# The start of a four-layer kernel: which transfers the first layer norms wait for, and where weights made on the chip are made

## The chip, the cores and the metric

The kernel runs on one core of one Trainium2 chip. The metric is the device time of one execution in microseconds (us), as the median over several executions.

## What is computed

The input `x` is 32 sequences of 64 tokens with 128 features, all in float32. Four layers are applied to it. Each layer adds a gated cross attention against a context `ctx_1024` of the same shape, and then a gated feed forward part. Cut to what matters here, the beginning is this:

```python
x = x + jnp.tanh(g_xattn[0]) * _L0_xattn_ref(_layernorm(x), ctx, ctx, mask, Wq, bq, Wk, bk, Wv, bv, Wo, bo)
x = x + jnp.tanh(g_ffn[0])   * _L0_ffn_ref(_layernorm(x), weight, aux_weight1, aux_weight2, bias)
...
def _L0_ffn_ref(x, weight, aux_weight1, aux_weight2, bias):
    h = jnp.einsum('btc,cd->btd', x, weight)
    h = jnp.einsum('btc,cd->btd', h, aux_weight1)
    h = jnp.einsum('btc,cd->btd', h, aux_weight2)
    return jnp.tanh(h + bias)
```

The layers after it end in mixtures of eight experts (layers 1, 2 and 3), to which tokens are routed.

## The kernel before

**Tiling.** Features lie on the 128 partitions. A tile is 4 sequences (256 tokens), and two tiles are a pair of 512 columns; there are `NPAIR = 4` pairs. Even pairs run on stream 0 and odd pairs on stream 1, each stream with its own buffers and four PSUM banks (`SA`, `SB`, `TP`, `OY`). Every engine runs both streams in turns: each stage (`norm_pe`, `heads_pe`, `ff0_pe`, ... and their counterparts `_act`, `_dve`, `_pool`) is a generator whose `yield`s are slots, and `weave` takes one slot of stream 0, then one of stream 1. The order of instructions on an engine is therefore fixed by hand. Three phases follow each other: layer 0 and the attentions of layer 1 (`a1_*`), then experts, then layer 2 (`a2_*`), experts, layer 3 (`a3_*`), experts.

**Inside a pair.** `a1_pe` runs a layer norm (L306 centres the two halves of x by a matmul, L317 takes the mean of the squares, GpSimd's `pow` at L363 the inverse root, L326 spreads it), then `heads_pe` (L438 to L441 project keys and queries, L430 the values, L470 masks, L479 scores, and so on), the next norm, the product with `ff0` at L835, and further stages. On VectorE `a1_dve` first waits for the pair's transfers and makes `maskA` (L1390), then runs the norm, then the heads, whose first instruction is L660 (the heads' keys) and whose first row maximum is L684. On GpSimd `norm_pool` ends with L368, which adds the bias `bog` to x; `heads_pool` scales the later keys (L631).

**Weights made on the chip.** `ff0` is the product of layer 0's three feed forward matrices (`weight`, `aux_weight1`, `aux_weight2`), two 128x128 products (L1820, L1825) with a copy after each on ScalarE (L1845, L1847). `bo` is, for the four attentions with heads, the output bias plus the value bias taken through the output matrix (four one-column products at L1822, four additions at L1886), and `bog` is `bo` times the gates' tanh (L1890). `tmp` and `a12` are parts of stream 0's buffer `otx`.

**The start.** SyncE issues all transfers in this order: constants; x, context, masks and row keys of pair 0; vectors; `w_early` (the matrices of the first three attentions); the three `ff0` matrices; x, context, masks and row keys of pair 1; `w_late` (the last attention's matrices); pairs 2 and 3; the first experts. The vectors, `w_early`, the `ff0` matrices and `w_late` raise one semaphore, `dma_w["front"]`, and TensorE, ScalarE and VectorE wait for all four of them (`FRONT`). TensorE then makes the weights, and only behind that comes the first norm:

```python
pe.wait_ge(dma_w["front"], FRONT)
...
pe.wait_ge(setup_act, 3)
pe.wait_ge(setup_dve, 2)
weave(*(lane_pe(s, c, 0) for s, c in zip(streams, cs)))
```

GpSimd starts its lanes once `bog` is there (`setup_dve` at 3).

Of the kernel before, what the change touches and what calls it, by code (L numbers as in the profile page):

```python
# [9 lines left out]
ALU = mybir.AluOpType  # L10
# [3 lines left out]
P = 128  # L14
# [3 lines left out]
T = BT * SEQ  # L18
NT = NSEQ // BT
W2T = 2 * T  # L20
NE = 8
# [71 lines left out]
def build(nc, fin, iin, consts, vecs, weights, out):  # L93
# [13 lines left out]
    with ExitStack() as ctx:  # L107
# [247 lines left out]
        def norm_pool(s, c, kind, second=False, biased=None):  # L355
            g = nc.gpsimd
            if kind != "rms":
                for _ in range(4 if second else 2):
                    g.wait_ge(*c.next("centred"))
            yield  # L360
            for at in range(0, 2 * PC if kind == "both" else PC, PC):
                g.wait_ge(*c.next("stat"))
                g.tensor_tensor(s.col(1)[:, at:at + PC], s.col(0)[:, at:at + PC], neghalf[:, 0:PC], ALU.pow)\  # L363
                 .then_inc(*c.give("rooted"))
            yield
            if biased is not None:
                x, bias = biased
                g.tensor_scalar(x, x, bias, None, ALU.add).then_inc(*c.give("x_biased"))  # L368
            yield
            if kind == "both":  # L370
                yield
# [50 lines left out]

        def heads_pe(s, c, wq, wk, wv, wo, xq, xkv, mask=None, rope=None, both=False):
            pe = nc.tensor
# [97 lines left out]
            for j in range(ROUNDS + 1):  # L522
# [5 lines left out]
                if j >= 1:  # L528
                    weigh(2 * j - 2)
                else:  # L530
                    if both:
                        pe.wait_ge(*c.next("normed"))
                    values(OY)
                yield
# [99 lines left out]

        def heads_dve(s, c, kbias_col, x, gate=None, inner=None, rope=False):
            dve = nc.vector
# [68 lines left out]

            for j in range(ROUNDS + 1):
                yield from idle(2)
                if j < ROUNDS:
                    maximum(2 * j)
                yield  # L710
                if j < ROUNDS:
                    shifted(2 * j)
                yield
                if j < ROUNDS:
                    maximum(2 * j + 1)
                yield
# [624 lines left out]
        def idle(slots):  # L1341
            for _ in range(slots):
                yield
# [7 lines left out]
        def wait_tile(engine, p):  # L1351
            engine.wait_ge(dma_tile[min(p, 2)], 64 if p < 2 else 64 * (NPAIR - 2))

        def rest_pe(s, c, l, p):
# [3 lines left out]
            if p == NPAIR - 1:  # L1358
                nc.tensor.wait_ge(ranks_taken, NG * l + 1)

        def a1_pe(s, c, p):
            wait_tile(nc.tensor, p)
            yield from norm_pe(s, c, "layer", X(p))
            yield from catch_up(p)
            yield from heads_pe(s, c, Wt("q0"), Wt("k0"), Wt("v0"), Wt("o0"), s.un[:, 0:PT], CTX(p),
                                lambda tile: s.maskA[:, tile, :, :])
            yield from norm_pe(s, c, "layer", X(p), after="x_new", halves=True)
            yield from ff0_pe(s, c)
            yield from norm_pe(s, c, "layer", X(p), after="x_new")
# [6 lines left out]
        def a1_act(s, c, p):  # L1376
            yield from norm_act(s, c, "layer")
            yield from catch_up(p)
            yield from heads_act(s, c, V("bk0"), V("bq0"))
            yield from norm_act(s, c, "layer")  # L1380
            yield from ff0_act(s, c)
# [5 lines left out]

        def a1_dve(s, c, p):
            wait_tile(nc.vector, p)
            nc.vector.tensor_scalar(s.maskA[:, :, :, :].rearrange("p a b k -> p a (b k)"), key_mask(p, IM0), 0.0,  # L1390
                                    FORBID, ALU.is_equal, ALU.mult)
            yield from norm_dve(s, c, "layer")
            yield from catch_up(p)
            yield from heads_dve(s, c, V("bk0"), X(p), gate=tg[:, 0:1])
            yield from norm_dve(s, c, "layer")
# [360 lines left out]

        FRONT = 16 * 4
        tmp = streams[0].otx[:, 0, :]
# [3 lines left out]
        with nc.Block() as block:  # L1762
            @block.sync
            def _(sp):
# [3 lines left out]

                def pair(p):
                    at = dma_tile[min(p, 2)]  # L1770
                    sp.dma_start(halves(X(p)), of_pair(fin, p)[:, :, FX:FX + T]).then_inc(at, 16)
                    sp.dma_start(halves(CTX(p)), of_pair(fin, p)[:, :, FC:FC + T]).then_inc(at, 16)
                    sp.dma_start(masks[:, 2 * p:2 * p + 2, :].bitcast(I32), int_pair(p)[:, :, 0:IM3]).then_inc(at, 16)
                    sp.dma_start(row_keys[:, 2 * p:2 * p + 2, :], int_pair(p)[:, :, IM3:ICOLS]).then_inc(at, 16)
# [15 lines left out]
                sp.dma_start(csb[:, :], consts).then_inc(dma_const, 16)  # L1790
                pair(0)
                sp.dma_start(vsb[:, :], vecs).then_inc(dma_w["front"], 16)
                sp.dma_start(wsb["early"][:, :], weights["early"]).then_inc(dma_w["front"], 16)
                sp.dma_start(tmp[:, 0:3 * P], weights["ff0"]).then_inc(dma_w["front"], 16)
                pair(1)
                sp.dma_start(wsb["late"][:, :], weights["late"]).then_inc(dma_w["front"], 16)
                for p in range(2, NPAIR):
                    pair(p)
                load_experts(0)
# [15 lines left out]
            def _(pe):  # L1815
                cs = [Counts(s.sems) for s in streams]
                SA, SB, OY = streams[1].SA, streams[1].SB, streams[1].OY
                pe.wait_ge(dma_const, 16)
                pe.wait_ge(dma_w["front"], FRONT)
                pe.matmul(SA[:, 0:P], tmp[:, P:2 * P], tmp[:, 2 * P:3 * P], start=True, stop=True).then_inc(setup_pe, 1)  # L1820
                for i, (w, b) in enumerate((("o0", "bv0"), ("o1", "bv1"), ("oa", "bva"), ("o3", "bv3"))):
                    mm = pe.matmul(OY[:, i:i + 1], Wt(w), V(b), start=True, stop=True)  # L1822
                mm.then_inc(setup_pe, 1)
                pe.wait_ge(setup_act, 2)
                pe.matmul(SB[:, 0:P], tmp[:, 0:P], a12, start=True, stop=True).then_inc(setup_pe, 1)  # L1825
                pe.wait_ge(setup_act, 3)
                pe.wait_ge(setup_dve, 2)
                weave(*(lane_pe(s, c, 0) for s, c in zip(streams, cs)))
# [11 lines left out]
            def _(a):  # L1840
                cs = [Counts(s.sems) for s in streams]
                a.wait_ge(dma_w["front"], FRONT)
                a.activation(tg[:, :], V("gx", 0, 8), ACT.Tanh).then_inc(setup_act, 1)
                a.wait_ge(setup_pe, 1)
                a.activation(a12, streams[1].SA[:, 0:P], ACT.Copy).then_inc(setup_act, 1)  # L1845
                a.wait_ge(setup_pe, 3)
                a.activation(ff0[:, :], streams[1].SB[:, 0:P], ACT.Copy).then_inc(setup_act, 1)  # L1847
                for l in range(len(PICKS)):
# [4 lines left out]
            def _(dve):  # L1853
# [24 lines left out]
                for i in range(3):  # L1878
                    dve.tensor_scalar(iota24[:, 8 * i:8 * i + 8], C("iota8"), 8.0 * i, None, ALU.add)
                dve.wait_ge(dma_w["front"], FRONT)  # L1880
                dve.tensor_scalar(cent2[:, :], V("cent", 0, NE), 2.0, None, ALU.mult)
                dve.scalar_tensor_tensor(out=centsq[:, :], in0=V("cent", 0, NE), scalar=-float(P),
                                         in1=V("cent", 0, NE), op0=ALU.mult, op1=ALU.mult)
                dve.wait_ge(setup_pe, 2)
                for i, b in enumerate(("bo0", "bo1", "boa", "bo3")):
                    last = dve.tensor_tensor(bo[:, i:i + 1], streams[1].OY[:, i:i + 1], V(b), ALU.add)  # L1886
                last.then_inc(setup_dve, 1)
                dve.wait_ge(setup_dve, 2)
                dve.wait_ge(setup_act, 1)
                dve.tensor_tensor(bog[:, :], bo[:, :], tg[:, 0:4], ALU.mult).then_inc(setup_dve, 1)  # L1890
                for l in range(len(PICKS)):
# [119 lines left out]
```

## Time and profile before

| what | value |
|---|---|
| median of 3 runs | 1195.5 us (1194.01 to 1198.51) |
| the profiled execution's own time | 1193.89 us |
| its span, first to last instruction | 1192.0 us |
| mean granted TensorE clock | 0.902 |
| TensorE busy | 1018.3 us (85% of the span) |
| VectorE busy | 690.2 us (58%) |
| ScalarE busy | 442.0 us (37%) |
| GpSimd busy | 376.5 us (32%) |

The span lies 1.9 us below the execution's own time. Busy shares are averages over the whole span. The program has 25259 instructions, and the stretch that the change touches directly is the first 66 us or so.

### The profile page before, as it was taken

To read this page: it belongs to the slowest core of one execution; us is meant where nothing else is said; L and a number is where in the kernel's file an instruction comes from. 1 tells how busy PE (TensorE), PEld (TensorE's weight loads), DVE (VectorE), ACT (ScalarE), POOL (GpSimd) and SP (SyncE) were. 2 spreads that over 40 slices of the span, in tenths; PEclk is the share of its full clock that TensorE was granted. 3 is DMA by queue.
4 is the path that set the end of the run, shared out by engine and by line. 5 is a ranking of instruction groups with operands and counts; after the bars stand their busy time and mean duration, and the time that the engine had idled before them with its cause. 6 is when DMAs were issued, how large, how long until landed. Compare 5 with 4: busy or idle time off the path is not lost.

```text
span 1192.0 us, 25259 instructions
## 1 busy us (share of the span) xinstructions
PE 1018.3 (85%) x9782; PEld 853.6 (72%) x9782; DVE 690.2 (58%) x1573; ACT 442.0 (37%) x969; POOL 376.5 (32%) x328
## 2 busy tenths in 40 slices
PE   5988979989699988989896988879699989799794
PEld 4766766767599876867475777747699957767783
DVE  3744657447566738483664757456566646465462
ACT  2643616426243324333251333415233336154230
POOL 1122045220331634412312520240523454353222
PEclk9998979979799989999896989989799989699697
DMA  9200001000342340000000000000122230010132
GB/s 347 60 1 1 2 5 51 1 1 2 97 130 70 84 183 10 14 1 1 1 2 5 28 22 2 1 1 2 32 72 85 64 131 22 1 37 2 45 88 72
DMA packets 54035, 52.95 MB, mean 44 GB/s; under 512 B 6816, under 2 KB 49312, under 8 KB 53024
## 3 DMA queue, kind: packets, MB, share of 16 engines
q1 hardware_dynamic: 48800, 40.85, 10.6%
q0 software_dynamic: 5120, 10.50, 3.0%
q8 instruction: 81, 1.33, 0.5%
q14 instruction: 34, 0.28, 0.1%
HBM read 34.02 MB, written 17.30 MB: 43 GB/s over the span
## 4 chain that ended last, share of the span: by engine, by line
PE 69%; DVE 18%; POOL 5%; issue 4%; DMA 1%; ACT 1%; SPq 1%; DVEq 0%; POOLq 0%
PE bank L1598 13%; PE bank L1610 7%; PE bank L505 6%; PE bank L492 5%; PE bank L306 4%; POOL small L363 3%; PE bank L287 3%; PE bank L479 3%; PE bank L326 3%; DVE probs L1049 3%; PE bank L865 3%; PE bank L317 2%; PE bank L937 2%; DVE mx L684 2%; PE bank L470 2%
## 5 line engine op out<-in xcount | busy, mean ns | idle before, releaser
L363 POOL TENSOR_TENSOR small<-small,neghalf 128x4 f32<-128x4 f32 x56 | 56.2, 1021 | 390.0 <-DVE small L385 258.9
L1598 PE MATMUL bank<-xTs,qx 128*128 128x128 f32 x1160 | 161.7, 288 | 9.5 <-DVE qx L1669 5.7
L1598 PEld LDWEIGHTS bank<-xTs,qx 128*128 128x128 f32 x1160 | 145.5, 199 | 21.7 <-issue 16.2
L1284 POOL DMA_INDIRECT yg<-ybuf,posi x80 | 79.0, 987 | 183.5 <-DMA ybuf<-otx 156.2
L684 DVE TENSOR_REDUCE mx<-bank 128x8 f32<-128x512 f32 x128 | 88.1, 689 | 52.4 <-PE bank L479 50.1
L1610 PE MATMUL bank<-wmoe,otx 128*128 x764 | 106.6, 277 | 4.4 <-DVE otx L1698 3.0
L1258 POOL DMA_INDIRECT xbuf<-rows,posi x80 | 80.6, 1008 | 62.8 <-DVE ebi L1245 35.8
L588 ACT ACTIVATE probs<-probs 128x512 f32<-128x512 f32 x128 | 74.7, 624 | 68.0 <-DVE probs L687 68.0
L1610 PEld LDWEIGHTS bank<-wmoe,otx 128*128 128x128 f32 x764 | 95.3, 192 | 5.9 <-issue 5.7
L584 ACT ACTIVATE probsT<-bank 128x512 f32<-128x512 f32 x128 | 73.2, 597 | 60.9 <-PE bank L492 58.5
L1669 DVE COPY qx<-wmoe 128x512 f32 (+1 forms) x122 | 64.1, 525 | 38.3 <-issue 30.7
L505 PEld LDWEIGHTS bank<-vblk,probsT 128*64 128x64 f32 x2048 | 67.8, 138 | 24.9 <-issue 18.2
L687 DVE TENSOR_TENSOR probs<-bank,mx 128x512 f32<-128x512 f32 x128 | 82.5, 686 | 2.2
L492 PE MATMUL bank<-csb,probs 128*128 128x128 f32 x512 | 76.9, 283 | 5.1 <-ACT probs L588 5.1
L1143 POOL TENSOR_TENSOR probs<-probs,mx 128x512 f32<-128x512 f32 x32 | 38.1, 1210 | 128.1 <-DVE mx L1064 128.1
L505 PE MATMUL bank<-vblk,probsT 128*64 128x18 f32 x2048 | 77.3, 213 | 0.0
L287 PE MATMUL bank<-warm_x,warm_w 128*128 128x224 bf16 x480 | 69.3, 263 | 0.0
L1686 DVE TENSOR_TENSOR otx<-otx,bank 128x384 f32<-128x384 f32 (+1 forms) x76 | 38.1, 502 | 48.8 <-ACT otx L1638 38.9
L1638 ACT ACTIVATE otx<-bank 128x384 f32<-128x384 f32 (+1 forms) x76 | 34.1, 449 | 82.6 <-PE bank L1598 82.6
L344 ACT ACTIVATE probs<-bank 128x256 f32<-128x256 f32 x80 | 30.8, 384 | 90.9 <-PE bank L306 88.9
L326 PE MATMUL bank<-csb,small 128*128 128x128 f32 x224 | 44.7, 352 | 21.6 <-POOL small L363 21.6
L492 PEld LDWEIGHTS bank<-csb,probs 128*128 128x128 f32 x512 | 56.0, 142 | 9.3 <-ACT probs L588 7.2
(265 smaller groups left out, 1975.8 us busy)
## 6 DMA issues: line engine op xcount, KB each, us to landing
ybuf<-otx SPq DMA_DIRECT2D x122, 64.0 KB
xblk<-xbuf SPq DMA_DIRECT2D x26, 256.0 KB
wmoe<-in_w_moe SPq DMA_DIRECT2D x3, 2048.0 KB, 9.4
wmoe<-in_w_moe SPq DMA_DIRECT2D x1, 3072.0 KB, 10.2
xbuf<-otx SPq DMA_DIRECT2D x2, 1472.0 KB, 20.0
wmoe<-in_w_moe SPq DMA_DIRECT2D x1, 1536.0 KB, 14.6
xbuf<-rows,posi POOLq DMA_INDIRECT x80, 2.3
yg<-ybuf,posi POOLq DMA_INDIRECT x80
```

What stands on the lines that cost most here:

```text
L287: nc.tensor.matmul(s.OY[:, 16 * VCOLS:], warm_w[:, :], warm_x[:, :], start=True, stop=True, skip_group_check=True)
L326: mm = pe.transpose(bank[:, i * P:(i + 1) * P], s.col(1)[:, at + i:at + i + 1].to_broadcast([P, P]), C("ident"))
L363: g.tensor_tensor(s.col(1)[:, at:at + PC], s.col(0)[:, at:at + PC], neghalf[:, 0:PC], ALU.pow)\
L492: mm = pe.transpose(TP[:, b * P:(b + 1) * P], s.probs[:, k % 2, b * P:(b + 1) * P], C("ident"))
L505: mm = pe.matmul(OY[b2 * SEQ:(b2 + 1) * SEQ, at:at + VCOLS], s.probsT[:, k % 2, q:q + SEQ], s.vblk[:, BT * tile + 2 * i + b2, 2 * g + hp, ...
L588: a.activation(s.probs[:, k % 2, :], s.probs[:, k % 2, :], ACT.Exp).then_inc(*c.give("exped"))
L684: link(c, dve.tensor_reduce(s.mx[:, k % 2, :], by_head((s.SA, s.SB)[k % 2][:, :]), AX.X, ALU.max))
L687: dve.tensor_tensor(by_head(s.probs[:, k % 2, :]), by_head((s.SA, s.SB)[k % 2][:, :]), s.mx[:, k % 2, :].unsqueeze(2).to_broadcast([P, 8, ...
L1258: nc.gpsimd.indirect_dma_start(xbuf[g].ap(), bass.IndirectOffsetOnAxis(ap=posi[g][:, k * GS + i:k * GS + i + 1], axis=0), rows[g][:, i, :] ...
L1284: nc.gpsimd.indirect_dma_start(yg[:, p % 2, k, i, :], None, ybuf[g].ap(), bass.IndirectOffsetOnAxis(ap=posi[g][:, j:j + 1], axis=0)).then_ ...
L1598: mm = pe.matmul(U[half][:, ch * P:(ch + 1) * P], w[:, 0:P], xTs[:, na % 3, :], start=True, stop=True)
L1610: mm = pe.matmul(YB[:, 0:P], aT[:, na % 3, ch * P:(ch + 1) * P], wmoe[:, bass.ds(e * (H * P) + at, P)], start=(ch == 0), stop=(ch == H - 1))
```

## The change

What an engine waits for before its first norm becomes `FIRST`: constants, x of pairs 0 and 1, and the vectors, which SyncE now issues first. Behind them come `w_early`, context, masks and row keys of pairs 0 and 1, then the `ff0` matrices; these two weight transfers are the new `FRONT`. `w_late` raises the semaphore of pairs 2 and 3. TensorE waits for the pair's transfers and for `FRONT` between the first norm and the first heads. The weights are made in two parts. The first (product of two `ff0` matrices, three of the biases, their gates) is made by stream 1 between its first norm and its heads; VectorE's share of it stands in the first round of the heads. The second (the last product of `ff0`, the fourth bias) is made by stream 0 between its first heads and the norm behind them. `maskA` is made behind the norm. GpSimd starts its lanes with the first memsets of VectorE, and waits for the gated biases where it adds them.

```diff
@@ norm_pool
                 x, bias = biased
+                g.wait_ge(setup_dve, 3)
                 g.tensor_scalar(x, x, bias, None, ALU.add).then_inc(*c.give("x_biased"))
@@ heads_pe (new argument settled), round 0
+                    if settled:
+                        pe.wait_ge(setup_act, 2)
+                        pe.wait_ge(setup_dve, 2)
                     values(OY)
@@ heads_dve (new argument behind)
             for j in range(ROUNDS + 1):
+                if behind is not None:
+                    next(behind, None)
                 yield from idle(2)
@@
         def wait_tile(engine, p):
-            engine.wait_ge(dma_tile[min(p, 2)], 64 if p < 2 else 64 * (NPAIR - 2))
+            engine.wait_ge(dma_tile[min(p, 2)], 48 if p < 2 else 64 * (NPAIR - 2) + 16)
+        def setup_pe_first():
+            pe, OY = nc.tensor, streams[1].OY
+            pe.wait_ge(dma_w["front"], FRONT)
+            pe.matmul(OY[:, 0:P], tmp[:, P:2 * P], tmp[:, 2 * P:3 * P], start=True, stop=True)
+            for i, (w, b) in enumerate((("o0", "bv0"), ("o1", "bv1"), ("oa", "bva"))):
+                mm = pe.matmul(OY[:, P + i:P + i + 1], Wt(w), V(b), start=True, stop=True)
+            mm.then_inc(setup_pe, 1)
+        def setup_pe_second():
+            pe, OY = nc.tensor, streams[0].OY
+            pe.wait_ge(setup_act, 2)
+            wait_tile(pe, NPAIR - 1)
+            pe.matmul(OY[:, 0:P], tmp[:, 0:P], a12, start=True, stop=True)
+            pe.matmul(OY[:, P:P + 1], Wt("o3"), V("bv3"), start=True, stop=True).then_inc(setup_pe, 1)
+        def setup_dve_first():
+            dve = nc.vector
+            dve.tensor_scalar(cent2[:, :], V("cent", 0, NE), 2.0, None, ALU.mult)
+            dve.scalar_tensor_tensor(out=centsq[:, :], in0=V("cent", 0, NE), scalar=-float(P),
+                                     in1=V("cent", 0, NE), op0=ALU.mult, op1=ALU.mult)
+            dve.wait_ge(setup_pe, 1)
+            dve.wait_ge(setup_act, 2)
+            for i, b in enumerate(("bo0", "bo1", "boa")):
+                last = dve.tensor_tensor(bo[:, i:i + 1], streams[1].OY[:, P + i:P + i + 1], V(b), ALU.add)
+            last.then_inc(setup_dve, 1)
+            dve.wait_ge(setup_dve, 2)
+            dve.tensor_tensor(bog[:, 0:3], bo[:, 0:3], tg[:, 0:3], ALU.mult).then_inc(setup_dve, 1)
+            yield
+        def setup_dve_second():
+            dve = nc.vector
+            dve.wait_ge(setup_pe, 2)
+            dve.wait_ge(setup_act, 3)
+            dve.tensor_tensor(bo[:, 3:4], streams[0].OY[:, P:P + 1], V("bo3"), ALU.add).then_inc(setup_dve, 1)
+            dve.wait_ge(setup_dve, 4)
+            dve.tensor_tensor(bog[:, 3:4], bo[:, 3:4], tg[:, 3:4], ALU.mult).then_inc(setup_dve, 1)
+        def setup_act_first():
+            a = nc.scalar
+            a.wait_ge(setup_pe, 1)
+            a.activation(a12, streams[1].OY[:, 0:P], ACT.Copy).then_inc(setup_act, 1)
+        def setup_act_second():
+            a = nc.scalar
+            a.wait_ge(setup_pe, 2)
+            a.activation(ff0[:, :], streams[0].OY[:, 0:P], ACT.Copy).then_inc(setup_act, 1)
         def a1_pe(s, c, p):
-            wait_tile(nc.tensor, p)
+            if p >= 2:
+                wait_tile(nc.tensor, p)
             yield from norm_pe(s, c, "layer", X(p))
+            if p == 1:
+                setup_pe_first()
+            if p < 2:
+                wait_tile(nc.tensor, p)
+                nc.tensor.wait_ge(dma_w["front"], FRONT)
             yield from catch_up(p)
             yield from heads_pe(s, c, Wt("q0"), Wt("k0"), Wt("v0"), Wt("o0"), s.un[:, 0:PT], CTX(p),
-                                lambda tile: s.maskA[:, tile, :, :])
+                                lambda tile: s.maskA[:, tile, :, :], settled=(p == 1))
+            if p == 0:
+                setup_pe_second()
             yield from norm_pe(s, c, "layer", X(p), after="x_new", halves=True)
+            if p == 0:
+                nc.tensor.wait_ge(setup_act, 3)
+                nc.tensor.wait_ge(setup_dve, 4)
             yield from ff0_pe(s, c)
@@ a1_act: setup_act_first() ahead of pair 1's heads_act, setup_act_second() behind pair 0's
@@ a1_dve
+            yield from norm_dve(s, c, "layer")
             wait_tile(nc.vector, p)
             nc.vector.tensor_scalar(s.maskA[:, :, :, :].rearrange("p a b k -> p a (b k)"), key_mask(p, IM0), 0.0,
                                     FORBID, ALU.is_equal, ALU.mult)
-            yield from norm_dve(s, c, "layer")
             yield from catch_up(p)
-            yield from heads_dve(s, c, V("bk0"), X(p), gate=tg[:, 0:1])
+            yield from heads_dve(s, c, V("bk0"), X(p), gate=tg[:, 0:1], behind=setup_dve_first() if p == 1 else None)
+            if p == 0:
+                setup_dve_second()
@@ the transfers (x_of, ctx_of and masks_of are the parts of pair())
-        FRONT = 16 * 4
+        FIRST, FRONT = 16 * 4, 16 * 2
                 sp.dma_start(csb[:, :], consts).then_inc(dma_const, 16)
-                pair(0)
-                sp.dma_start(vsb[:, :], vecs).then_inc(dma_w["front"], 16)
+                x_of(0, dma_const)
+                x_of(1, dma_const)
+                sp.dma_start(vsb[:, :], vecs).then_inc(dma_const, 16)
                 sp.dma_start(wsb["early"][:, :], weights["early"]).then_inc(dma_w["front"], 16)
+                ctx_of(0)
+                masks_of(0)
+                ctx_of(1)
+                masks_of(1)
                 sp.dma_start(tmp[:, 0:3 * P], weights["ff0"]).then_inc(dma_w["front"], 16)
-                pair(1)
-                sp.dma_start(wsb["late"][:, :], weights["late"]).then_inc(dma_w["front"], 16)
+                sp.dma_start(wsb["late"][:, :], weights["late"]).then_inc(dma_tile[2], 16)
@@ TensorE's start (its nine lines that make the weights go)
-                pe.wait_ge(dma_const, 16)
-                pe.wait_ge(dma_w["front"], FRONT)
+                pe.wait_ge(dma_const, FIRST)
+                pe.wait_ge(setup_dve, 1)
@@ ScalarE's start (its two copies go)
-                a.wait_ge(dma_w["front"], FRONT)
+                a.wait_ge(dma_const, FIRST)
@@ VectorE's start (its making of cent2, centsq, bo and bog goes)
-                dve.wait_ge(dma_const, 16)
+                dve.wait_ge(dma_const, FIRST)
@@ GpSimd's start
-                pool.wait_ge(setup_dve, 3)
+                pool.wait_ge(setup_dve, 1)
```

## Rows read from the trace of the kernel before

**Rows 1.** The profile page: its first line, and the chain that ended last, by engine.
```profile
span 1192.0 us, 25259 instructions
...
PE 69%; DVE 18%; POOL 5%; issue 4%; DMA 1%; ACT 1%; SPq 1%; DVEq 0%; POOLq 0%
```

**Rows 2.** The chain that ended last, 0 to 60 us: start, length, what.
```profile
7.71 5.89 DMA w_late<-in_w_late
...
13.73 0.77 PE bank L1820 x2
...
17.00 3.75 PE bank L306 x8
...
20.75 0.77 PE bank L287 x8
...
25.44 0.49 PE bank L438 x2
```

**Rows 3.** Timeline of SyncE: start of an issue, its length, line, transfer.
```profile
1.64 0.46 SPq L1772 DMA_DIRECT2D ctxs<-in_fin  x1
...
2.14 0.47 SPq L1773 DMA_DIRECT2D masks<-in_iin  x1
...
3.16 0.47 SPq L1792 DMA_DIRECT2D vsb<-in_vecs  x1
...
4.15 0.43 SPq L1794 DMA_DIRECT2D otx<-in_w_ff  x1
```

**Rows 4.** Landing of those four transfers: issue row, count, KB, us from issue start.
```profile
ctxs<-in_fin SPq DMA_DIRECT2D x1, 256.0 KB, 3.7
...
masks<-in_iin SPq DMA_DIRECT2D x1, 256.0 KB, 3.6
...
vsb<-in_vecs SPq DMA_DIRECT2D x1, 110.0 KB, 3.6
...
otx<-in_w_ff SPq DMA_DIRECT2D x1, 192.0 KB, 6.6
```

**Rows 5.** Timeline of all engines, 5 to 45 us.
```profile
5.08 0.17 DVE L1865 MEMSET before<- 128x128 f32 x1
...
14.54 0.28 ACT L1845 ACTIVATE otx<-bank 128x128 f32<-128x128 f32 x1 [0.71 <-PE bank L1820]
...
16.04 0.35 DVE L1886 TENSOR_TENSOR bo<-bank,vsb 128x1 f32<-128x1 f32 x4 [2.18 <-PE bank L1822]
...
16.50 0.49 DVE L1390 TENSOR_SCALAR maskA<-masks 128x256 bf16<-128x256 int32 x2
...
21.36 1.86 PE L317 MATMUL bank<-csb,probs 128*128 128x1 f32 x16
...
24.74 3.12 POOL L368 TENSOR_SCALAR xs<-xs,bog 128x512 f32<-128x512 f32 x2
...
26.09 2.47 DVE L660 SCALAR_TENSOR_TENSOR qx<-bank,vsb,csb 128x1024 f32<-128x1024 f32 x2
...
29.68 3.75 POOL L631 TENSOR_TENSOR qx<-qk,csb 128x1024 f32<-128x1024 f32 x2 [1.82 <-ACT qk L574]
...
30.86 1.42 DVE L684 TENSOR_REDUCE mx<-bank 128x8 f32<-128x512 f32 x2 [2.31 <-PE bank L479]
...
43.38 1.03 PE L470 MATMUL bank<-maskA,identb 128*128 128x512 bf16 x4
```

**Rows 6.** Timeline of all engines after the first attention.
```profile
65.21 1.89 PE L306 MATMUL bank<-xs,csb 128*128 128x256 f32 x8
...
68.71 0.16 DVE L385 TENSOR_SCALAR small<-bank 128x4 f32<-128x4 f32 x1 [2.81 <-PE bank L317]
```

**Rows 7.** Cores' view; TensorE by window: length, busy, instructions, granted clock, DMA.
```profile
core 0: 1192.0 us, clock 0.902
...
88.00:90.00 2.00, 0.21 (x2) 1.00 0.00 0
...
94.00:96.00 2.00, 2.00 (x3) 0.50 0.00 0
```

More of the change, by code:

```diff
@@ L421, in build, with heads_pe @@
         UNITS, ROUNDS = 8, 4
-        def heads_pe(s, c, wq, wk, wv, wo, xq, xkv, mask=None, rope=None, both=False):
+        def heads_pe(s, c, wq, wk, wv, wo, xq, xkv, mask=None, rope=None, both=False, settled=False):
             pe = nc.tensor
@@ L633, in heads_pool, with heads_dve @@
             yield from idle(7 * (ROUNDS + 1) + 2)
-        def heads_dve(s, c, kbias_col, x, gate=None, inner=None, rope=False):
+        def heads_dve(s, c, kbias_col, x, gate=None, inner=None, rope=False, behind=None):
             dve = nc.vector
@@ L1378, in a1_act @@
             yield from catch_up(p)
+            if p == 1:
+                setup_act_first()
             yield from heads_act(s, c, V("bk0"), V("bq0"))
+            if p == 0:
+                setup_act_second()
             yield from norm_act(s, c, "layer")
@@ L1391, in a1_dve @@
                                     FORBID, ALU.is_equal, ALU.mult)
-            yield from norm_dve(s, c, "layer")
             yield from catch_up(p)
-            yield from heads_dve(s, c, V("bk0"), X(p), gate=tg[:, 0:1])
+            yield from heads_dve(s, c, V("bk0"), X(p), gate=tg[:, 0:1], behind=setup_dve_first() if p == 1 else None)
+            if p == 0:
+                setup_dve_second()
             yield from norm_dve(s, c, "layer")
@@ L1767, in _, with x_of, ctx_of, masks_of @@
                 halves = lambda t: t.rearrange("q (a n) -> q a n", a=2)
-                def pair(p):
+                def x_of(p, to):
+                    sp.dma_start(halves(X(p)), of_pair(fin, p)[:, :, FX:FX + T]).then_inc(to, 16)
+                def ctx_of(p):
+                    sp.dma_start(halves(CTX(p)), of_pair(fin, p)[:, :, FC:FC + T]).then_inc(dma_tile[min(p, 2)], 16)
+                def masks_of(p):
                     at = dma_tile[min(p, 2)]
-                    sp.dma_start(halves(X(p)), of_pair(fin, p)[:, :, FX:FX + T]).then_inc(at, 16)
-                    sp.dma_start(halves(CTX(p)), of_pair(fin, p)[:, :, FC:FC + T]).then_inc(at, 16)
                     sp.dma_start(masks[:, 2 * p:2 * p + 2, :].bitcast(I32), int_pair(p)[:, :, 0:IM3]).then_inc(at, 16)
@@ L1790, in _ @@
                 sp.dma_start(csb[:, :], consts).then_inc(dma_const, 16)
-                pair(0)
-                sp.dma_start(vsb[:, :], vecs).then_inc(dma_w["front"], 16)
+                x_of(0, dma_const)
+                x_of(1, dma_const)
+                sp.dma_start(vsb[:, :], vecs).then_inc(dma_const, 16)
                 sp.dma_start(wsb["early"][:, :], weights["early"]).then_inc(dma_w["front"], 16)
+                ctx_of(0)
+                masks_of(0)
+                ctx_of(1)
+                masks_of(1)
                 sp.dma_start(tmp[:, 0:3 * P], weights["ff0"]).then_inc(dma_w["front"], 16)
-                pair(1)
-                sp.dma_start(wsb["late"][:, :], weights["late"]).then_inc(dma_w["front"], 16)
+                sp.dma_start(wsb["late"][:, :], weights["late"]).then_inc(dma_tile[2], 16)
                 for p in range(2, NPAIR):
-                    pair(p)
+                    x_of(p, dma_tile[2])
+                    ctx_of(p)
+                    masks_of(p)
                 load_experts(0)
@@ L1816, in _ @@
                 cs = [Counts(s.sems) for s in streams]
-                SA, SB, OY = streams[1].SA, streams[1].SB, streams[1].OY
-                pe.wait_ge(dma_const, 16)
-                pe.wait_ge(dma_w["front"], FRONT)
[L1820 to L1827, printed above, removed]
+                pe.wait_ge(dma_const, FIRST)
+                pe.wait_ge(setup_dve, 1)
                 weave(*(lane_pe(s, c, 0) for s, c in zip(streams, cs)))
@@ L1841, in _ @@
                 cs = [Counts(s.sems) for s in streams]
-                a.wait_ge(dma_w["front"], FRONT)
+                a.wait_ge(dma_const, FIRST)
                 a.activation(tg[:, :], V("gx", 0, 8), ACT.Tanh).then_inc(setup_act, 1)
[L1844 to L1847, printed above, removed]
                 for l in range(len(PICKS)):
@@ L1879, in _ @@
                     dve.tensor_scalar(iota24[:, 8 * i:8 * i + 8], C("iota8"), 8.0 * i, None, ALU.add)
[L1880 to L1890, printed above, removed]
                 for l in range(len(PICKS)):
```

## The prediction

> **What bounds the kernel now.** I read the page first. TensorE makes 69% of the chain that ended last [rows 1], so time saved at a place where the chain stands on TensorE, or waits ahead of it, is saved at the end unless something later waits for another reason. Then I read the chain over the first 60 us [rows 2]. It begins in SyncE's queue, waits for `w_late` until 7.71 + 5.89 = 13.60, passes the making of the weights from 13.73, and reaches the first norm's L306 at 17.00. From 25.44, the first head projection, it stays on TensorE until the first row maximum at 30.86 [rows 2, 5]. So 17.00 us pass before the first norm, and two things fill them: a transfer that the norm doesn't use, and 3.3 us of setup that it doesn't use either. Third, I read SyncE's issues and landings, to see which transfer lands when [rows 3, 4]. Last, I read the engines' timeline over the places to which the setup moves [rows 5, 6].
>
> **The sum is made against the profiled execution**, 1193.9 us with a span of 1192.0. The median of the runs is 1195.5, or 1.6 more. I take the difference that comes out of the trace from the median.
>
> **Start of the first norm.** The new `FIRST` is four transfers. In the queue x of pair 1 takes the place of pair 0's context (256 KB, issued at 1.64, landed 3.7 later, at 5.3), and the vectors take that of the masks (issued at 2.14, 3.6 to landing, 5.7), with 110 KB in place of 256 [rows 3, 4]. Bounds: not before 5.3, and not behind 6.8, where the vectors landed with 256 KB more ahead of them (3.16 + 3.6). I take 5.7, nearest to the row of the same queue slot. TensorE's other new wait, VectorE's memset at 5.08, is over at 5.3 [rows 5]. With the 0.13 us from landing to first matmul of [rows 2] the norm starts at about 5.9, where it was 17.00: **11.1 us gained**, 10.0 to 11.6 at the bounds.
>
> A rule speaks for more: the Trainium skill's page "DMA: Bandwidth & Descriptors" (Anatomy of one DMA) gives a fixed 2.0 us plus bytes over 436 GB/s, an estimate of about 5 us for the vectors and some 0.8 us more gain. The context's row disagrees: by that rule it would have landed at about 4.6, and it took until 5.3. I stay with the rows.
>
> **Does the norm then wait for weights?** The norm took 25.44 - 17.00 = 8.4 us [rows 2], so from 5.9 it ends at 14.3. Behind it TensorE needs pair 0's transfers and `FRONT`, whose last transfer is now the `ff0` matrices, twelfth in the queue instead of eighth. They landed at 4.15 + 6.6 = 10.7 [rows 3, 4] with 770 KB less ahead, and `w_late`, thirteenth, at 13.60 [rows 2]; so 10.7 and 13.6 bound it. Either is ahead of 14.3. Cost taken: 0. Margin at the late bound: 0.7 us.
>
> **First part of the setup, between the projections.** Stream 1 issues it on TensorE between stream 0's projections and its own, where the chain is on TensorE. It is one 128x128 product and three one-column products, each two instructions in the trace. A one-column instruction costs 1.86 / 16 = 0.12 us, a 128x256 one 1.89 / 8 = 0.24 [rows 5, 6]. So 6 x 0.12 + 2 x (0.12 to 0.24) = 0.95 to 1.2; I take **+1.0 us**. At the lower TensorE clock it would be double, 1.9 at most taken. VectorE's share (two small multiplies, three bo additions, one bog) stands behind L660 and before L684, where VectorE sat idle for 2.31 us. Four bo additions took 0.35; with the others I put it at 0.8. `maskA`, 0.49 for both streams, now also lies between norm and heads. Together 1.3 against 2.31, widened by TensorE's 1.0: hidden. ScalarE's copy (0.28) falls in front of stream 1's query copy. The `settled` wait stands before stream 1's L430 values, a full pass of stream 0's values later, so it too should be passed at once. Without that cover L684 would be up to 1.3 late.
>
> **GpSimd.** L368 (two, 3.12 us) moves from 24.74 behind `bog`, and L631 (3.75) queues behind it [rows 5]. In old time that is 30.9 + 3.12 + 3.75 = 37.8, and the later keys are first needed for tile 1 at 43.38. Cost 0, with 5.6 us in hand.
>
> **Second part, behind pair 0's first heads.** TensorE issues one 128x128 and one one-column product in front of L306 at 65.21: 2 x (0.12 to 0.24) + 2 x 0.12 = 0.5 to 0.7, of which about 0.1 to 0.2 fell into its wait for x. I take **+0.45 us**. It also waits there for pairs 2 and 3 and `w_late`; from [rows 2] `w_late` is there some 40 us earlier. ScalarE's copy and VectorE's two small operations have until VectorE's next row at 68.71 [rows 6]. Cost 0; at the lower clock the sum is at most 1.0.
>
> **The rise of the clock.** The granted clock's column shows no fall at the start, but durations do: L306's eight instructions took 3.75 us at 17.00 and 1.89 at 65.21 [rows 2, 6], so the first ran at the lower of the two levels, 1.2 GHz. Just behind, L287 took its ordinary 0.77: the rise came near 20.7, 3.7 us after L306's start and 7 us after the setup's first matmul. The change takes that setup away as a lead. Counted from L306's start the new rise comes at 9.6, and nothing is lost. Counted from the first matmul of all it comes at 12.9, and L287 (0.77) and stream 0's half of L317 (0.93) double: 1.7 lost. I take the middle, **+0.9**.
>
> The Trainium skill's page "TensorE: Matmul & The Clock Gate" (What's actually happening) says that the gate's observation runs freely and does not restart with the kernel, so the moment of the rise differs from run to run. By that rule the loss is drawn anew in each run, the rival "late clock" below; no row of one execution can show the spread.
>
> **Sum:** -11.1 + 1.0 + 0.45 + 0.9 = -8.75, say **-8.8 us**. On the profiled execution 1193.9 - 8.8 = 1185.1; on the median 1195.5 - 8.8 = **1186.7 us**.
>
> **Rivals.**
> *Late clock.* The rise comes only within the dense projections or behind them. For it: TensorE now comes to the centring from complete idleness, without the setup's matmuls ahead; and how much idleness can cost is in the trace, where after 0.21 us of work in 88 to 90 the clock read 0.50 at 94 to 96 [rows 7]. Against it: the centring alone is 3.75 us without a gap. Price: at worst 1.7 and the 5.4 us from 25.44 to 30.86, so 7.1 in place of 0.9, a gain of 2.6; half of that, about 1190.2 us. It is in the class "same" from a loss of 3.7 on.
> *The weights gate after all.* `ff0` or the masks land behind the norm's end. It decides only from 14.3; at 15.5, two us beyond `w_late`'s landing, TensorE waits 1.2 and the time is about 1187.9. Against it: the total ahead of `ff0` is less than that ahead of `w_late`.
> *Slower, by the clock further down.* The mean granted clock is 0.902 [rows 7], which at levels 1 and 0.5 is 0.098 x 1192 / 0.5 = 234 us at the lower level, in stretches such as that at 94 to 96. Shifting the lanes against each other (0.5 us of extra TensorE work for stream 0, L368 late) could add such stretches. Each us at the lower level costs half a us where TensorE bounds. From 17.6 more of them the 8.8 are eaten (mean clock about 0.894), and from 30 (0.89) the kernel is slower by 0.5%, near 1201.5. Against it: behind the first norm order and durations stay what they were; three runs of the same kernel spread by only 4.5 us.
>
> **Chances.** Forecast case (gain 6 to 10.5): 0.79. Late clock, gain under 6: 0.12. Weights gate: 0.04, mostly still over 6 gained. Slower: 0.05. About 0.5%, 6 us, is what a measurement of this kernel tells from no change. Faster: 0.79 and 0.03 = 0.82; same 0.13; slower 0.05.
>
> **Range.** Forecast case at its best: -11.6 + 0.95 + 0.4 = -10.2, at its worst -10.0 + 1.9 + 1.0 + 1.7 = -5.4: 1185.3 to 1190.1. The two medians move by themselves by about 1.5 us, and half of the late-clock cases lie above. I give 1183.5 to 1191.5.
>
> **What the profile after will show.** L306 starts at 5.5 to 7 (step 1). L438 starts at about 14.3 to 16 with no DMA as its releaser (weights don't gate). The setup's four products lie between stream 0's and stream 1's projections in about 1.0 us, and VectorE's small operations end before L684, now near 30.86 - 9.2 = 21.7. L306 of the second norm comes near 56.5. L287 behind the first L306 takes 0.8 if the clock rose in time, 1.5 if not. The mean granted clock stays within 0.90 +- 0.005. The prediction is wrong if L438 waits on a transfer, if the first row maximum comes later than 24, or if the 9 us are there at 60 us and gone at the end.

## The result, and the profile after

| | median us | runs | range |
|---|---|---|---|
| before | 1195.0 | 6 | 1193.95 to 1198.51 |
| changed | 1187.9 | 6 | 1183.28 to 1191.29 |

The ratio of the changed kernel to the one before is 0.9923, with a 95% interval of 0.9901 to 0.9945: 9.2 us faster, between 6.6 and 11.8. In the control below, beside other runs of both, it was 0.9931 (0.9907 to 0.9956). The plain medians differ by 7.1 us here and by 9.9 us there. The forecast was 8.8.

I read the start first. This is the chain that ended last, in the changed kernel (start, length, what); it answers to [rows 2].

```profile
2.14 3.73 DMA vsb<-in_vecs
...
5.91 3.68 PE bank L306 x8
9.59 0.77 PE bank L287 x8
10.35 0.81 PE bank L317 x8
...
13.62 0.65 PE bank L326 x4
14.27 0.55 PE bank L439 x2
14.82 0.86 PE bank L440 x2
15.68 0.22 PE bank L1370 x2
15.90 0.56 PE bank L1372 x6
16.47 0.54 PE bank L439 x2
...
17.86 0.86 PE bank L442 x4
```

The chain now leaves SyncE's queue with the vectors, which land at 2.14 + 3.73 = 5.87, and L306 starts at 5.91 instead of 17.00: 11.1 us. The first head projection (L439, L438 before) starts at 14.27 instead of 25.44 and carries no transfer as its releaser. Between stream 0's projections and stream 1's stand L1370 and L1372, the first part of the setup. From the first projection to L442 (L441 before) it is 17.86 - 14.27 = 3.59 us where it was 28.08 - 25.44 = 2.64, so that part costs 0.95.

Next the places where the other engines do their shares. The timeline of all engines in the changed kernel answers to [rows 5]:

```profile
16.50 0.28 ACT L1407 ACTIVATE otx<-bank 128x128 f32<-128x128 f32 x1
...
18.71 0.16 DVE L1393 TENSOR_TENSOR bog<-bo,tg 128x3 f32<-128x3 f32 x1
18.98 3.12 POOL L369 TENSOR_SCALAR xs<-xs,bog 128x512 f32<-128x512 f32 x2 [5.41 <-DVE bog L1393]
...
20.65 1.42 DVE L688 TENSOR_REDUCE mx<-bank 128x8 f32<-128x512 f32 x2 [1.78 <-PE bank L480]
22.07 3.73 POOL L635 TENSOR_TENSOR qx<-qk,csb 128x1024 f32<-128x1024 f32 x2
...
33.16 1.03 PE L471 MATMUL bank<-maskA,identb 128*128 128x512 bf16 x4
```

ScalarE's copy (L1407) is over at 16.78, before ScalarE's next work at 17.90. Of VectorE's six small operations the last is shown; all end at 18.87 and L688, its first row maximum (L684 before), starts at 20.65 with 1.78 us of idleness in front of it: hidden. GpSimd adds the biases (L369) as soon as `bog` is there, and the later keys (L635) are ready at 25.80, well ahead of the masks of tile 1 at 33.16.

The second part of the setup, behind the first heads, answers to [rows 6]:

```profile
55.00 0.38 PE L1379 MATMUL bank<-otx 128*128 128x128 f32 x2
...
55.22 0.28 PE L1380 MATMUL bank<-vsb,w_late 128*128 128x1 f32 x2
...
55.37 1.97 PE L306 MATMUL bank<-xs,csb 128*128 128x256 f32 x8
55.54 0.28 ACT L1412 ACTIVATE ff<-bank 128x128 f32<-128x128 f32 x1 [1.13 <-PE bank L1380]
...
56.12 0.16 DVE L1402 TENSOR_TENSOR bog<-bo,tg 128x1 f32<-128x1 f32 x1
...
58.95 0.16 DVE L386 TENSOR_SCALAR small<-bank 128x4 f32<-128x4 f32 x1 [2.67 <-PE bank L317]
```

ScalarE's copy (L1412) and VectorE's two operations (the second of them, L1402, is shown) are over at 56.3, ahead of VectorE's next work at 58.95. TensorE's four instructions push the norm back. The first product with `ff0` (L841, L835 before) shows what is left at this point:

```profile
L835 PE MATMUL bank<-un,ff x8: 592/622/697, 71.6 to 224.5; 128*128 128x512 f32 x8
```

```profile
L841 PE MATMUL bank<-un,ff x8: 592/617/697, 61.9 to 218.7; 128*128 128x512 f32 x8
```

It starts at 61.9 instead of 71.6: 9.7 us gained. At L442 the lead was still 28.08 - 17.86 = 10.22, so the second part cost 0.52. Yet the spans of these two executions, 1192.0 and 1189.2, differ by 2.8 only. So the next question is where the other 6.9 went. Two lines further down, in both traces, place it (the last two numbers before the semicolon are the first and last start in the span):

```profile
L865 PE MATMUL bank<-xn,w_mid x128: 379/379/634, 442.8 to 723.9; 128*128 128x256 f32 x128
```

```profile
L871 PE MATMUL bank<-xn,w_mid x128: 379/379/634, 432.7 to 714.0; 128*128 128x256 f32 x128
```

```profile
L1100 PE MATMUL bank<-cent,xn x32: 175/256/362, 1020.9 to 1104.9; 128*128 128x8 f32 x32
```

```profile
L1106 PE MATMUL bank<-cent,xn x32: 221/361/362, 1011.1 to 1102.8; 128*128 128x8 f32 x32
```

At 442.8 and at 723.9 (432.7 and 714.0 in the changed kernel) it is ahead by 10.1 and 9.9 us. The last two lines are of layer 3's routing: at its first instruction, at 1020.9, the lead is 9.8, at its last, at 1104.9, it is 2.1. So 7.7 us went between them. The granted clock in the first part of this stretch, before and then changed (length, TensorE busy, instructions, clock, DMA share, GB/s):

```profile
1010.00:1020.00 10.00, 8.07 (x50) 0.86 0.00 0
1020.00:1030.00 10.00, 8.95 (x59) 0.67 0.01 2
1030.00:1040.00 10.00, 7.46 (x30) 0.50 0.00 0
```

```profile
1000.00:1010.00 10.00, 8.20 (x50) 0.80 0.00 0
1010.00:1020.00 10.00, 10.00 (x50) 0.50 0.01 2
1020.00:1030.00 10.00, 6.41 (x30) 0.50 0.00 0
```

The windows are set 10 us apart, so that they cover about the same work. The same instructions in the same order run partly at the upper level before and at the lower one after. Two of them are enough to see it, first before, then changed:

```profile
1021.26 0.37 PE L1104 MATMUL bank<-centsq,csb 128*128 128x8 f32 x2
1021.49 0.37 PE L1100 MATMUL bank<-cent,xn 128*128 128x8 f32 x2
```

```profile
1011.81 0.57 PE L1110 MATMUL bank<-centsq,csb 128*128 128x8 f32 x2
1012.24 0.57 PE L1106 MATMUL bank<-cent,xn 128*128 128x8 f32 x2
```

They stand 0.23 us apart in the first and 0.43 in the second. At L306 just ahead (1011.79 and 1001.81) the lead was 9.98 us, at the L306 of stream 0 behind (1037.49 and 1030.63) it was 6.86. Another 1.2 us go up to the L306 at 1088.37 (1082.68), and the rest in the second part of the routing behind it, where the granted clock was 0.67 from 1096 to 1106 before and 0.50 from 1090 to 1100 after. The profiled execution of the changed kernel was also the slowest of its six, with a mean granted clock of 0.896; the other five had 0.899 to 0.904. Over 92 executions, in seven sets of changed or edited kernels and two of the kernel before, with each set's own mean taken off, a mean clock lower by 0.001 goes with 0.75 us more (correlation -0.84), and what scatters by 2.7 us scatters by 1.4 around that line. A single pair of traces can therefore not carry a comparison of 9 us at its end; its first 70 us can.

### The profile page after: what moved, and what is told of

Its sections match the earlier page's. It is cut to its first block, busy times and chain, and to the rows that moved or that the text cites. A ratio compares the mean times of both kernels' runs of the same rounds, so it can differ in the third digit from the quotient of the medians.

```text
span 1189.2 us, 25265 instructions
## 1 busy us (share of the span) xinstructions
PE 1023.4 (86%) x9782; PEld 857.8 (72%) x9782; DVE 688.9 (58%) x1574; ACT 441.7 (37%) x969; POOL 375.9 (32%) x328
## 4 chain that ended last, share of the span: by engine, by line
PE 70%; DVE 18%; POOL 5%; issue 4%; DMA 1%; ACT 1%; SPq 0%; DVEq 0%; POOLq 0%
PE bank L1668 12%; PE bank L1680 7%; PE bank L506 6%; PE bank L493 4%; PE bank L306 4%; PE bank L287 4%; POOL small L363 3%; PE bank L480 3%; PE bank L326 3%; PE bank L871 3%; PE bank L317 2%; DVE probs L1055 2%; PE bank L943 2%; DVE mx L688 2%; PE bank L471 2%
## 5 line engine op out<-in xcount | busy, mean ns | idle before, releaser
L688 DVE TENSOR_REDUCE mx<-bank 128x8 f32<-128x512 f32 x128 | 88.1, 689 | 51.6 <-PE bank L480 49.4
L506 PEld LDWEIGHTS bank<-vblk,probsT 128*64 128x64 f32 x2048 | 67.5, 137 | 25.0 <-issue 17.9
L287 PE MATMUL bank<-warm_x,warm_w 128*128 128x224 bf16 x480 | 70.3, 266 | 0.0
L326 PE MATMUL bank<-csb,small 128*128 128x128 f32 x224 | 46.3, 361 | 20.2 <-POOL small L363 20.2
## 6 DMA issues: line engine op xcount, KB each, us to landing
wmoe<-in_w_moe SPq DMA_DIRECT2D x1, 3072.0 KB, 10.1
```

The costliest lines, as they stand in the source:

```text
L287: nc.tensor.matmul(s.OY[:, 16 * VCOLS:], warm_w[:, :], warm_x[:, :], start=True, stop=True, skip_group_check=True)
L326: mm = pe.transpose(bank[:, i * P:(i + 1) * P], s.col(1)[:, at + i:at + i + 1].to_broadcast([P, P]), C("ident"))
L506: mm = pe.matmul(OY[b2 * SEQ:(b2 + 1) * SEQ, at:at + VCOLS], s.probsT[:, k % 2, q:q + SEQ], s.vblk[:, BT * tile + 2 * i + b2, 2 * g + hp, ...
L688: link(c, dve.tensor_reduce(s.mx[:, k % 2, :], by_head((s.SA, s.SB)[k % 2][:, :]), AX.X, ALU.max))
```

## The experiments

The theory (T): what is gained ahead of the first heads arrives whole at the end, and the draws of the clock scatter around it. Rivals: G, that some 2.5 us are given back behind 64 us by the new order; S, that a gate taken away is replaced by the next one; and, for the clock at the start, that its rise is fixed by the place or is drawn in each run.

**The changed kernel again**, nothing edited.

> The changed kernel once more, as a control. Theory T (translation: what is gained before the first heads arrives at the end, and only the draws of the TensorE clock scatter around it): its product with ff0 (L841) starts at 61.9 us, 9.7 earlier than the same product before, and the time is 9.2 to 9.7 us below before, about 1185.7. Rival G (about 2.5 us are given back behind 64 us, because biases and later keys now come late on GpSimd and the setup sits between the heads): 7.1 below before, about 1187.9. In both the first L306 starts at 5.9, and L306's eight instructions take 3.7 us.

Ratio 0.9931 (0.9907 to 0.9956), which is 8.3 us of the 1196.6 that 25 runs of the kernel before gave on average. L841 stood at 62.4, because the vectors landed at 6.37, half a us later than in the first trace. The interval, 5.3 to 11.1 us, holds both what T and what G says: this run doesn't tell them apart.

**The early start taken away.**

```diff
                 pe.wait_ge(dma_const, FIRST)
+                pe.wait_ge(dma_w["front"], FRONT)
                 pe.wait_ge(setup_dve, 1)
```

> The changed kernel with the early start taken away: TensorE also waits for w_early and the ff0 matrices ahead of the first norm, the setup stays between the stages. T: the ff0 matrices landed at 6.78 + 5.2 = 12.0, so L306 starts at 12.1, 6.2 later than in the changed kernel; L841 at 68.1; time 6.2 above the control and 3.5 below before. G: 6.2 above the control too, but only 1.0 below before, within noise of it.

Ratio 0.9962 (0.9939 to 0.9985), 4.5 us below before, between 1.8 and 7.3. T's 3.5 lies inside, G's 1.0 outside. It is no wide margin: L306 started at 11.64 and not at 12.1, by which both forecasts become half a us larger. Against the control it is 3.7 us slower by the two ratios, where both theories said 6.2 and the start, 5.2 later than the control's, says 5.2; with about 3 us of uncertainty that decides nothing. L841, though, came at 71.3 and not 6.2 later than in the changed kernel, and the chain shows why:

```profile
11.64 3.75 PE bank L306 x8
15.39 1.43 PE bank L287 x8
...
20.09 1.12 PE bank L326 x4
21.20 0.85 PE bank L439 x2
22.05 1.61 PE bank L440 x2
...
24.45 0.54 PE bank L439 x2
```

Against the changed kernel's chain L287 takes 1.43 in place of 0.77, the spread (L326) 1.12 in place of 0.65, and stream 0's projections 0.85 and 1.61 in place of 0.55 and 0.86, while stream 1's are at 0.54 again. The clock rose late, fell and rose; that is 2.2 us up to L442, and a further low stretch (granted clock 0.66 from 33 to 38) took 1.4. Together that is the 3.7 us by which L841 came later than 11.64 and the changed kernel's 61.9 - 5.91 explain. This is what the prediction had as the rival "late clock", here in a kernel that waits longer. A second trace of the same kernel asks whether the late start causes it.

> The kernel that waits for the weights ahead of the first norm, one more look. In its first trace the warming matmuls behind the centring took 1.43 us, the second spread 1.12 and the first projections 0.85 and 1.61, so it reached L841 3.2 us later than its start explains. If the clock's steps are drawn in each run: other durations this time, L841 between 67.6 and 71.3. If the late start itself (12 us of idle TensorE) causes them: the same durations, L841 near 71.3 again.

```profile
12.78 3.40 PE bank L306 x8
16.18 0.77 PE bank L287 x8
...
20.22 0.65 PE bank L326 x4
...
21.43 0.86 PE bank L440 x2
```

None of the slow pieces appeared again: L306 itself took 3.40, all behind it up to L442 ran at the upper level, and L841 came at 68.5 in spite of a start 1.1 us later. The start is 6.9 us behind the changed kernel's and L841 6.6 behind. So the clock's steps differ between two executions of one program, and the late start doesn't cause them. (The execution took 1197.7 us, beside a single one of the kernel before with 1199.8.)

**One wait loosened in the kernel before.** The fourth bias is a wrong number here; the work is the same.

```diff
-        FRONT = 16 * 4
+        FRONT = 16 * 3
...
-                sp.dma_start(wsb["late"][:, :], weights["late"]).then_inc(dma_w["front"], 16)
+                sp.dma_start(wsb["late"][:, :], weights["late"]).then_inc(dma_tile[2], 16)
```

> The kernel before, with one wait loosened: w_late no longer belongs to what the start waits for (it raises the semaphore of pairs 2 and 3), nothing else is moved. Its setup takes the third attention's output matrix in place of the fourth's for the fourth bias, so that bias is a wrong number and the work the same. T: the gate is the landing of the ff0 matrices at about 10.7, L306 starts at about 14.1, and all of those 2.9 us arrive at the end, about 1192.1. Rival S (the gate hides nothing that counts, the time of one gate among noise): no difference from before. G has nothing to give back here and says 2.9 too.

Ratio 0.9969 (0.9950 to 0.9989), 3.7 us faster, between 1.3 and 6.0. L306 started at 14.25, so 2.75 earlier, and L835 at 69.4, 2.2 earlier; the rest is a late rise of the clock (L287 took 1.28). S is out: the one transfer in the gate cost about what its landing says.

**TensorE kept busy ahead of the first norm.**

```diff
-                dve.memset(warm_x[:, :], 1.0)
+                dve.memset(warm_x[:, :], 1.0).then_inc(setup_dve, 1)
...
+                pe.wait_ge(setup_dve, 1)
+                keep_warm(streams[1], 24)
                 pe.wait_ge(dma_const, FIRST)
```

> The changed kernel, with 24 warming matmuls (those of L287) on TensorE from about 1.5 us on, while it waits for the first transfers. If the centring runs at the lower clock because TensorE was idle ahead of it: L306 still starts at 5.9, its eight instructions take 1.9 instead of 3.7 us, everything behind is 1.8 us earlier (L841 at 60.1), time 1.8 below the control. If work ahead of the norm doesn't count or the level is low for another reason (fresh operands, transfers at the same time): L306 takes 3.7 us as before and the time is that of the control.

```profile
1.45 4.50 PE bank L287 x24
5.95 1.91 PE bank L306 x8
```

L306 starts at 5.95 and takes 1.91 instead of 3.68, and L841 comes at 60.2. So the lower level at the centring comes from what TensorE did ahead of it, not from the transfers that ran beside it in both kernels. Full idleness isn't needed for it: in the kernel before, the setup's matmuls took 2.9 us from 13.73 to 16.65, and L306 at 17.00 took 3.75 all the same. Ratio to before 0.9920 (0.9891 to 0.9949); against the control's 0.9931 the timing alone shows nothing, the trace shows 1.8 us.

**A finer gate**: constants and x of pair 0 for stream 0's norm, x of pair 1 for stream 1's, the vectors only for what reads them.

```diff
-        FIRST, FRONT = 16 * 4, 16 * 2
+        FIRST, FRONT = 16 * 2, 16 * 2
...
-                x_of(1, dma_const)
-                sp.dma_start(vsb[:, :], vecs).then_inc(dma_const, 16)
+                x_of(1, dma_w["b2"])
+                sp.dma_start(vsb[:, :], vecs).then_inc(dma_w["mid"], 16)
                 sp.dma_start(wsb["early"][:, :], weights["early"]).then_inc(dma_w["front"], 16)
+                sp.dma_start(tmp[:, 0:3 * P], weights["ff0"]).then_inc(dma_w["front"], 16)
...
+            if p == 1:
+                nc.tensor.wait_ge(dma_w["b2"], 16)
+                nc.tensor.wait_ge(setup_dve, 1)
             yield from norm_pe(s, c, "layer", X(p))
```

> The changed kernel with a finer first gate: TensorE starts stream 0's norm once constants and x of pair 0 are there, stream 1's once x of pair 1 and VectorE's memsets are there; the vectors are waited for only by ScalarE's tanh behind stream 0's norm, by VectorE ahead of the heads and by the setup; the ff0 matrices are issued right behind w_early. T: constants and x of pair 0 land at 4.3, L306 starts at 4.4, the clock rises 3.7 us later as in all traces so far, everything behind is 1.5 earlier (L841 at 60.4), about 1.5 below the control. Rival S (a lower gate hides nothing more, because the next wait, for weights or x of pair 1, takes its place): L841 at 61.9, no difference.

L306 started at 4.36 and L841 at 60.7; L287 took 0.97, which is 0.2 of the 0.3 missing against the 60.4. (The expectation's "as in all traces so far" overlooked two late rises, L287 at 1.43 and 1.28 above.) Ratio 0.9917 (0.9890 to 0.9945), 9.9 us below before. No wait took the place of the one removed.

**Both together.**

> The finer gate and 16 warming matmuls from about 1.5 us on. T: both gains add, since the weights land by about 9.5 and the norm ends at about 11.0: L306 starts at 4.4 and takes about 1.9 to 2.5, L841 at 58.6 to 59.2, the time about 3 below the control. S: the weights or the clock take the place of the waits removed and no more is gained than with the warming alone.

```profile
1.45 3.17 PE bank L287 x16
4.61 2.22 PE bank L306 x8
...
11.52 0.55 PE bank L439 x2
```

L306 takes 2.22, from 4.61, the first projection comes at 11.52 and L841 at 59.1. Ratio 0.9880 (0.9850 to 0.9910): 14.3 us, between 10.7 and 17.9, below before, and the fastest kernel of the study (median 1180.5). The trace accounts for 2.8 to 3.3 us against the changed kernel. The timed distance from the control is about twice that; the intervals of the two ratios touch, and these six runs had the higher mean clock (0.903 against 0.900, beside runs of the kernel before with 0.904 and 0.902), so the trace's number is the one to keep.

**The first part of the setup, issued twice on TensorE.**

```diff
             mm.then_inc(setup_pe, 1)
+   (ahead of it: the three one-column products and the 128x128 product once more, to unused columns)
```

> The changed kernel with TensorE's share of the first setup issued twice (two 128x128 products and six one-column products in place of one and three; the doubles are not used). If this share lies on the chain as forecast, at 1.0 us each: L841 at 62.7 instead of 61.9, VectorE's first row maximum at 21.4 instead of 20.65. If it is hidden in a wait, both stay. The whole time can't tell 0.8 us.

The chain of this kernel, to be read against the changed kernel's above:

```profile
6.53 3.58 PE bank L306 x8
...
14.80 0.55 PE bank L439 x2
...
19.29 0.86 PE bank L442 x4
```

From the first projection to L442 it is 19.29 - 14.80 = 4.49 against 3.59: the second copy costs 0.90, as the first cost 0.95. It lies on the chain. L841 came at 63.3 from a start 0.62 later, which leaves 0.8. The row maximum came at 22.07 instead of 20.65, of which 0.62 is the later start again. (One execution, 1191.7 us; the whole time says nothing here.)

**The kernel before a second time, the changed one a third time.**

> The kernel before, once more, for a second look at when its clock rises and where its low stretches lie. If the rise is tied to the first dense work, L306 takes 3.7 us again with the first warming matmuls at full speed; if it is drawn anew, L306's duration or that of L287 behind it differs by up to 1.7 us. Behind 64 us the stretches at the lower level differ from those of the first trace by some us, at the same instructions.

> The changed kernel, a third trace. Drawn: L306 3.7 us again, L287 behind it between 0.77 and 1.5, L841 between 61.9 and 66. Fixed by the place: 0.77 a fourth time. Between 1000 and 1040 us the lower level lies at other instructions than in the other traces.

In the kernel before L306 took 3.78 and L287 1.08 (0.77 in its first trace), and the lower levels behind 64 us differed too: from L835 to the first L865 it was 367.9 us in place of 371.2. That execution took 1190.5 us. In the changed kernel the third trace has a late rise:

```profile
6.02 3.78 PE bank L306 x8
9.81 1.49 PE bank L287 x8
11.30 1.03 PE bank L317 x8
```

L287 and stream 0's means take 2.52 in place of 1.58, so 0.94 is lost; L841 came at 63.1. That execution was nevertheless the fastest single one of this kernel (1181.5 us), with a mean clock of 0.904. From 1000 to 1040 us the three traces of the changed kernel had mean clocks of 0.58, 0.70 and 0.70. (The kernel before had 0.76 in the same window, but its first 10 us hold earlier work.)

**All twelve traces together** say more on G than any of the times. Three are of the kernel before or its edit, nine of the changed kernel or its edits (the new order). The first row goes from the product with `ff0` (L835, L841) to the first instruction of layer 3's routing (L1100, L1106), the second from there to its last, the third from there to the end of the span:

| us | order of before (3 traces) | new order (9 traces) |
|---|---|---|
| `ff0` to routing | 946.4 to 949.5, mean 948.4 | 945.4 to 949.2, mean 948.0 |
| within the routing | 84.0, 84.1, 87.0 | 84.0, 84.1, 84.1, 84.1, 86.9, 87.0, 91.7, 91.7, 91.8 |
| routing to end | 85.9 to 87.1 | 86.1 to 87.2 |

Up to the routing nothing is given back: G's 2.5 us would show in the means. Within the routing there are three values, and one program meets all of them: the changed kernel took 91.7, 86.9 and 84.0 in its three traces, and the kernel with the early start taken away 84.1 and 91.8. Whether the long one is more frequent in the new order, three traces against nine can't say.

## Why the prediction held, and which step missed

- **Start of the norm.** Forecast 5.9, measured 5.91, 6.41 and 6.02 in three traces. The vectors landed 0.1 to 0.6 us behind the 5.7 at which the masks had landed in the same queue slot [rows 3, 4]. The estimate of about 5 by the Trainium skill's page "DMA: Bandwidth & Descriptors" (Anatomy of one DMA) did not come true; the landings were 5.87 to 6.48 over four traces. That section of the Trainium skill gives its sum for one transfer that GpSimd issues, and it was applied here to the last of four in a row from SyncE.
- **Weights don't gate.** The `ff0` matrices landed at 6.78 + 5.2 = 12.0, within the stated 10.7 to 13.6, and TensorE asked for them at 14.3. The rival that they gate found nothing. The finer gate with the warming matmuls shows how far this goes: with the norm ending at 11.5 and the matrices issued earlier there is still no wait.
- **First part of the setup.** Forecast 1.0, measured 0.95, and 0.90 for a second copy. VectorE's and ScalarE's shares were hidden as forecast, with 1.78 us left in front of the row maximum. A slip in the forecast's bounds: double of 0.95 to 1.2 is 1.9 to 2.4, so its worst case should have been half a us worse. It didn't matter, as the setup's matmuls took 0.22 and 0.56 us in each of its three traces.
- **GpSimd.** Forecast 0; the later keys were ready 7.4 us ahead of need.
- **Second part.** Forecast 0.45, measured 0.52.
- **The clock at the start: the step that missed.** It was entered as +0.9, "the middle" of 0 and 1.7. The setup ahead of the norm had given the old kernel no lead: its L306 was at the lower level all the same. Measured, the late rise costs 0, 0 and 0.94 in three traces of the changed kernel and 0 and 0.31 in two of the one before (0.51 in its edit), so the difference is 0.2 or less, with few draws behind it. Without this term the sum is 11.1 - 1.0 - 0.45 = 9.65, and the first trace has 9.7 at L841. The Trainium skill's page "TensorE: Matmul & The Clock Gate" (What's actually happening), by which the moment of the rise differs between executions of one kernel, is borne out: L287 took 0.77 in one and 1.49 in another. The late rise belongs to the scatter, not to the sum.
- **The end.** Forecast 8.8 gained, 1186.7 us; measured 1187.9, with 9.2 (6.6 to 11.8) and 8.3 (5.3 to 11.1) by the ratios. That 8.8 lies between the two is partly luck: without the term that missed the sum is 9.65, and the intervals are 5 us wide. The prediction named as a sign of being wrong that the 9 us are there at 60 us and gone at the end. In the profiled execution they were mostly gone (9.7 and 2.8), and in the runs they were not. What acted there is its rival on the other side, the clock further down: 7.7 us went in layer 3's routing, in a step that the same program took in one trace of three. Whether a us or two is given back on average stays open: the intervals allow it, and the mean granted clock was 0.900 over the 14 runs of the changed kernel and 0.902 and 0.904 over 25 and 11 of the one before, of which about 0.001 is only that 11 us of idle start, counted as full clock, are gone; the 0.001 that remains on the control's side would be worth about 1 us at the 0.75 us per 0.001 found above. What speaks against it is the kernel that starts later in the same new order, which kept 4.5 us where 3.5 were due, and the equal length of all traces up to the routing.

## What to carry to other kernels

Look at the first instruction of the longest chain and ask which of the transfers in its gate it reads. Time in front of the first matmul was passed through whole here, so price it by the landing of the last transfer that is really needed in the queue slot that it will have, and price setup that moves behind it by its instructions on the engine that bounds. In the ten traces without warming matmuls TensorE did its first dense work at the lower clock (L306 in 3.4 to 3.8 us); 16 or 24 matmuls on constants, issued while it waited anyway, brought that to 2.22 and 1.91. Judge a change of under 1% by the trace up to the point where the orders agree again, then by the lengths of the stretches behind it over several traces, and the whole time only over many runs, beside the mean granted clock.

## What the runs showed of the hardware

Landings of the same transfer in the same queue slot differ between executions: the vectors 5.87, 5.98, 6.37 and 6.48 us, `w_late` of the kernel before 13.60 and 12.98. That alone moves the start by 0.6 us. And the clock can rise, fall and rise again within the first 13 us of work, as in the chain from 11.64 above, at a cost of some 2.2 us there, and not do so in the next execution of the same program. Layer 3's routing takes 84, 87 or 91.7 us, in the same instructions, and in twelve traces nothing between.
